# One of seven output batches moves from TensorE to GpSimd in a graph-attention and mixture-of-experts kernel

### Which function is being tuned?

```python
x = x + gat(layernorm(x))                  # first graph attention, 6250 nodes x 256, 100000 edges
y = layernorm(x)
# second graph attention (4 heads x 4 experts) gives 4 scores a node
scores = layernorm_affine(gat2(y)).reshape(M, HEADS, 4).mean(1)
topk_s, topk_i = top_k(scores, 2)
w = softmax(topk_s)
out = 0
for ei in range(4):
    g = where(topk_i == ei, w, 0.0).sum(-1)                  # the gate of this expert, per node
    hh = gelu(y @ W1[ei] + b1[ei])
    out = out + g[..., None] * (hh @ W2[ei] + b2[ei])        # the weighted sum that the change acts on
x = x + out
```

### Which lines change?

Batch 4 leaves the list of TensorE's batches. GpSimd takes it after its last gather has landed, once the gates of part 3 are there: for each half of the batch it scales the four experts' products in place by four multiplications with the gate broadcast along the row (1024 elements a partition in the first half, 768 in the second), then adds the four to x by four dependent additions. ScalarE makes no diagonals for batch 4, VectorE has no adds for it. In ScalarE's queue the store of batch 4 now stands behind that of batch 3 and ahead of that of batch 5; before, batch 5 came first.

```diff
--- before.py
+++ after.py
@@ -1754,7 +1754,7 @@
 
 
     R = 3
-    BY_PE, BY_VECTOR = (0, 1, 2, 3, 4, 6), 5
+    BY_PE, BY_POOL, BY_VECTOR = (0, 1, 2, 3, 6), 4, 5
     PAIRS = tuple((a, min(a + 2, BATCH)) for a in range(0, BATCH, 2))
     HALVES = ((0, 4), (4, BATCH))
 
@@ -1770,7 +1770,7 @@
 
         B, size = BATCH, BATCH * E * DIM
         self.batches = self.T // B
-        assert self.T % B == 0 and sorted(self.BY_PE + (self.BY_VECTOR,)) == list(range(self.batches))
+        assert self.T % B == 0 and sorted(self.BY_PE + (self.BY_POOL, self.BY_VECTOR)) == list(range(self.batches))
         assert len(banks) == 2 * len(self.PAIRS) and self.BY_VECTOR + self.R >= self.batches
         self.ring = [space[:, z * size:(z + 1) * size].rearrange("p (e t d) -> p t e d", t=B, e=E) for z in range(self.R)]
         each = E * P
@@ -1778,6 +1778,7 @@
                          for room in diagonals for a in range(0, room.shape[1] - each + 1, each)]
         self.added = {i: len(self.PAIRS) * (n + 1) for n, i in enumerate(self.BY_PE)}
         self.s_v, self.s_out, self.s_gates, self.s_weighed = sem("v"), sem("out"), sem("gates"), sem("weighed")
+        self.s_pooled, self.s_scaled = sem("pooled"), sem("scaled")
         self.s_x = [sem(f"x{i}") for i in range(self.batches)]
         self.s_diagonal, self.s_tile = sem("diagonal"), sem("tile")
         self.s_ring = [[sem(f"ring{z}_{half}") for half in range(2)] for z in range(self.R)]
@@ -1868,6 +1869,8 @@
     def store(self, a, i):
         if i == self.BY_VECTOR:
             a.wait_ge(self.s_weighed, self.E * BATCH)
+        elif i == self.BY_POOL:
+            a.wait_ge(self.s_pooled, self.E * len(self.HALVES))
         else:
             a.wait_ge(self.s_v, self.added[i])
         self.put(a, i * BATCH, (i + 1) * BATCH)
@@ -1894,6 +1897,24 @@
                     v.wait_ge(self.s_weighed, first + (e - 1) * (hi - lo) + (k - lo) + 1)
                 v.scalar_tensor_tensor(out=self.x[:, t, :], in0=self.ring[z][:, k, e, :], scalar=self.gate[:, t, e:e + 1],
                                        in1=self.x[:, t, :], op0=ALU.mult, op1=ALU.add).then_inc(self.s_weighed, 1)
+
+    def gpsimd(self, g, part):
+        i, E = self.BY_POOL, self.E
+        g.wait_ge(self.s_gates, part + 1)
+        g.wait_ge(self.s_x[i], 16)
+        for half, (lo, hi) in enumerate(self.HALVES):
+            self.brought(g, i, half)
+            at = slice(i * BATCH + lo, i * BATCH + hi)
+            for e in range(E):
+                rows = self.ring[i % self.R][:, lo:hi, e, :]
+                g.tensor_tensor(rows, rows, self.gate[:, at, e:e + 1].to_broadcast([P, hi - lo, self.DIM]), ALU.mult)\
+                    .then_inc(self.s_scaled, 1)
+            for e in range(E):
+                g.wait_ge(self.s_scaled, E * half + e + 1)
+                if e:
+                    g.wait_ge(self.s_pooled, E * half + e)
+                g.tensor_tensor(self.x[:, at, :], self.x[:, at, :], self.ring[i % self.R][:, lo:hi, e, :], ALU.add)\
+                    .then_inc(self.s_pooled, 1)
 
 
 def divide(q, v, whole, rest, quotient, spare, d):
@@ -2971,6 +2992,7 @@
                                 col.patch(g)
                             col.bring(g, t)
                         col.all_brought(g)
+                        mix.gpsimd(g, 3)
 
                     @block.vector
                     def _(v):
@@ -3033,7 +3055,6 @@
                                 mix.add(v, i)
                         mix.weigh(v, 0)
                         mix.weigh(v, 1)
-                        mix.add(v, 4)
                         mix.add(v, 6)
 
                     @block.scalar
@@ -3073,16 +3094,13 @@
                         gates.self_weights(a, 4)
                         mix.diagonals(a, 3, 3, 4, 7)
                         gates.deviations(a, 4)
-                        mix.diagonals(a, 4, 3, 0, 3)
+                        mix.store(a, 1)
                         gates.expert_weights(a, 4)
-                        mix.store(a, 1)
-                        mix.diagonals(a, 4, 3, 3, 7)
+                        mix.diagonals(a, 6, 4, 0, 7)
                         mix.store(a, 2)
-                        mix.diagonals(a, 6, 4, 0, 4)
                         mix.store(a, 3)
-                        mix.diagonals(a, 6, 4, 4, 7)
+                        mix.store(a, 4)
                         mix.store(a, 5)
-                        mix.store(a, 4)
                         mix.end(a)
 
                     @block.tensor
```

### What does the profiler show before the change?

How to read it: one execution, slowest core, us unless ns; L and a number is a source line. 1 busy time by engine, 2 the same in 40 slices (tenths; PEclk the granted TensorE clock), 3 DMA queues, 4 the chain that set the end, 5 groups by cost and what they waited for, 6 DMA issues and landing times. The chain is left out here.

```text
span 2568.6 us, 26451 instructions
## 1 busy us (share of the span) xinstructions
PE 1832.8 (71%) x7734; PEld 1422.7 (55%) x7740; DVE 1953.4 (76%) x3934; ACT 683.8 (27%) x1492; POOL 1673.6 (65%) x1747
## 2 busy tenths in 40 slices
PE   4721623546545454666675999999999999999948
PEld 3521102334434343343444777888888888878737
DVE  8887877999878788767685856777667777666767
ACT  7810001223222222131332531211111211111146
POOL 0000777777777777777762777777777777777752
PEclk9855866677777676787887989999999999999969
DMA  5121226567666666575756741222222222222289
GB/s 175 59 16 44 70 61 204 187 224 254 221 200 221 200 221 207 178 240 186 241 201 230 217 128 31 50 50 62 49 49 49 49 49 61 49 41 49 63 290 343
DMA packets 154255, 354.42 MB, mean 138 GB/s; under 512 B 55176, under 2 KB 95934, under 8 KB 144594
## 3 DMA queue, kind: packets, MB, share of 16 engines
q1 hardware_dynamic: 69169, 195.54, 21.4%
q0 software_dynamic: 68672, 120.59, 20.1%
q10 hardware_dynamic: 16324, 37.29, 3.8%
HBM read 180.24 MB, written 172.06 MB: 137 GB/s over the span
## 5 line engine op out<-in xcount | busy, mean ns | idle before, releaser
L654 POOL DMA_INDIRECT at_ring<-table,e_col x732 | 694.8, 949 | 223.1 <-issue 223.1
L2236 POOL DMA_INDIRECT at_ring<-table,at_idx x693 | 673.5, 972 | 211.2 <-issue 210.9
L2328 PE MATMUL at_psS<-at_ring,at_hot 128*128 128x260 f32 x1584 | 436.6, 439 | 92.4 <-DVEq L2434 84.5
L2328 PEld LDWEIGHTS at_psS<-at_ring,at_hot 128*128 128x128 f32 x1584 | 319.2, 218 | 201.0 <-issue 71.1
L1647 PE MATMUL ffn_psH<-xnT,ffn_space 128*128 (+1 forms) x896 | 362.5, 548 | 0.3 <-ACT ffn_space L1714 0.3
L1660 PE MATMUL ffn_psY<-ffn_space 128*128 128x256 f32 x1568 | 359.1, 381 | 0.0
L2350 ACT ACTIVATE at_ring<-at_psS 128x520 f32<-128x520 f32 (+1 forms) x432 | 238.0, 567 | 453.9 <-PE at_psS L2328 453.9
L926 DVE SCALAR_TENSOR_TENSOR pick_prod<-const_iota,pick_tile,pick_rows 128x400 f32<-128x400 f16 x292 | 171.0, 627 | 246.9 <-PE pick_rows L906 238.0
L1660 PEld LDWEIGHTS ffn_psY<-ffn_space 128*128 128x128 f32 x1568 | 299.5, 191 | 53.8 <-issue 13.4
L1714 ACT ACTIVATE ffn_space<-ffn_psH,ffn_b 128x448 f32<-128x448 f32 x224 | 129.9, 631 | 661.2 <-PE ffn_psH L1647 661.1
L1647 PEld LDWEIGHTS ffn_psH<-xnT,ffn_space 128*128 128x128 f32 x896 | 268.1, 311 | 47.8 <-issue 2.4
(11 more groups left out here) (436 smaller groups left out, 2569.8 us busy)
## 6 DMA issues: line engine op xcount, KB each, us to landing
at_sums<-at_ring SPq DMA_DIRECT2D x72, 1452.0 KB, 6.1
products<-ffn_space ACTq DMA_DIRECT2D x28, 512.0 KB
at_ring<-table,e_col POOLq DMA_INDIRECT x831, 2.8
at_sums<-at_ring SPq DMA_DIRECT2D x16, 768.0 KB, 3.3
late_space<-products SPq DMA_DIRECT2D x24, 512.0 KB, 6.2
at_ring<-table,at_idx POOLq DMA_INDIRECT x693, 2.9
products<-ffn_space ACTq DMA_DIRECT2D x28, 384.0 KB
late_space<-products SPq DMA_DIRECT2D x24, 384.0 KB, 5.5
```

The lines of the kernel that those rows point to most:

```text
L654: g.indirect_dma_start(self.ring[z][:, k, 0:TW], None, self.table, bass.IndirectOffsetOnAxis(ap=self.runs.col[:, u * U + k:u * U + k + 1], ...
L2236: g.indirect_dma_start(self.ring[z][:, k, 0:self.TW], None, self.table, bass.IndirectOffsetOnAxis(ap=self.idx[:, z, k:k + 1], axis=0)).the ...
L2328: last = pe.matmul(self.psS[at % 2][:, k - lo, 0:TW], self.hot[:, b, k, :], rows[:, b * self.SUB + k, 0:TW], start=True, stop=True)
```

### How long did it take before?

| what | value |
|---|---|
| measured, median of 3 | 2568.72 us |
| profiled execution | 2570.27 us, span 2568.6 us |
| TensorE matmul, busy share of the span | 71% |
| VectorE | 76% |
| ScalarE | 27% |
| GpSimd | 65%, nearly all in issuing indirect DMAs |
| GB/s in the last two of 40 slices | 290, 343 |
| chain that ended last, its last piece | VectorE add, 2562.64 us for 0.42 us |

### What did the forecast say?

GpSimd's batch and the stores behind it were to bound the end: start about 2527 us, 32 us of work to about 2560 us, 13 us of turns to 2573 us, stores to 2582 us; range 2562 to 2597 us.

### What happened to the run time?

The kernel now needs 0.71% more time.

The changed kernel took 2587.11 us (median of 4, 2586.45 to 2588.36) against 2568.44 us of the kernel before: ratio 1.0071, 95% interval 1.0058 to 1.0084. The profiled execution took 2587.36 us, its span is 2585.6 us, 17.0 us longer than the span of before. (The medians lie 18.7 us apart; the profiled execution of before was 1.8 us above its median.)

The account below looks back on a forecast made before the run.

Parts of the forecast that it names:

- 13 us of turns: GpSimd's batch 4 beside VectorE's last gates and weighing: engines take turns, adding about 13 us to GpSimd's end, to 2573 us.
- 9 us of stores: End of ScalarE's queue: stores of batches 5 and 6 wait behind batch 4's, about 2.7 MB, some 9 us at 343 GB/s.
- GpSimd's own time: GpSimd's 16 operations on batch 4, from about 2527 us: 32 us estimated, at least 16 us, ending about 2560 us undisturbed.
- The alternative that the prediction named: VectorE's last gates: each operation waits out a 2 us GpSimd operation, gates end near 2571 us, span near 2593 us; no chance given.
- the floor: End of the kernel without TensorE's batch 4: 2563 us at best, VectorE's work to 2557.3 us with 5.5 us behind it.
- The forecast's sum: VectorE after the last gates at 2541.1 us: adds about 2.3 us, weighing 11.16 us, adds about 2.5 us, so 2557.3 us.

### Why was the prediction right in its outcome and wrong in who pays?

**The main cause.** The kernel became slower because GpSimd's 16 tensor-tensor operations on batch 4 run beside VectorE's last gates (batches 5 and 6), and a VectorE operation with two operands in SBUF has to wait until the GpSimd operation of that kind in progress is over. Fifteen gate operations were held 1.5 us each on average, the gates took 35.2 us instead of 13.0 us, and everything behind them came later. The change took 2587.1 us against 2568.4 us of the kernel before. With GpSimd's batch left out the gates took 12.9 us and the kernel 2565.5 us, against 2570.0 us of the kernel before on the same chip. With GpSimd's operations replaced by memsets of the same elements, which read nothing and kept it busy for 27.7 us, they took 12.95 us. With its operations cut into tiles of 256 elements, the gates took 20.6 us. With GpSimd started behind the gates they took 12.9 us, and VectorE's weighing of batch 5 took 24.4 us more instead.

**The account.** The profiled execution reached the last gates 0.9 us earlier than before. The gates took 22.2 us more. From their end to the end of the span it was 23.2 us in place of 27.5 us, 4.3 us less. So 22.2 - 4.3 - 0.9 = 17.0 us, the difference of the spans.

**Direction: right; size: near, and partly by luck.** 2582 us was forecast, from 2562 to 2597 us, and 2587.1 us was measured: 18.7 us more than before, where the forecast had some 13. The forecast added 13 us of turns and 9 us of stores to GpSimd's end. Neither was paid there, and that their sum is close to the 22.2 us that the gates lost is chance.

**GpSimd's own time: right.** Twice the rate of an iota of 1016 elements in 1.144 us gave 32 us; it took 31.5 us beside the gates and 32.1 us beside the weighing. The Trainium skill (GPSIMD Engine Reference, Performance versus the Vector engine) has 4497 ns for an addition of 2048 fp32 elements, which would be an estimate of 31.5 us for these 14,336 elements. The trace agrees with the sum, turns included, and less with its parts: by the same figure an operation of 1024 elements is estimated at 2.25 us, and the additions took 2.34 to 2.50 us, the multiplications 1.89 to 1.93 us.

**The step that failed: who bears the turns.** The forecast let the two engines take turns and put the wait, 13 us (given without a working), on GpSimd, whose end at 2573 us and whose stores would then close the span. The trace shows the reverse. GpSimd ended at 2559.0 us, where it was expected without any disturbance, and VectorE bore 22.2 us. Taking turns is lopsided here: after nearly each VectorE operation of 0.2 to 0.4 us GpSimd starts one of 1.6 to 2.5 us, so VectorE waits out most of a long operation each time, while GpSimd waits out a short one. With GpSimd behind the gates, a multiplication of 1024 elements took 2.08 us beside the weighing and 1.90 us beside VectorE's adds from PSUM, a loss of 0.18 us, where a weighing operation was held 1.6 us on average. The gates are a chain of dependent steps and stand ahead of batch 6 on all other engines, so the loss was on the path. The alternative that the prediction named, each gate operation waiting out a GpSimd operation of 2 us, with gates to 2571 us and 2593 us in all, had the mechanism, and its 30 us of waits were too many. Fifteen operations were held, but for 1.5 us on average: twelve of them began 0.03 to 0.5 us after GpSimd's operation and three 0.7 to 0.8 us after it, behind operations that aren't held, and the work of the gates itself went on between GpSimd's operations and beside them.

The Trainium skill (SBUF — State Buffer, Who interferes with whom and SBUF: two separate sides) says that such a VectorE instruction contends with a GpSimd instruction that reads SBUF and not with one that only writes, and that the one behind is blocked for the whole instruction. The runs agree on all three: a gate operation of 56 elements took 1.77 us beside a multiplication, 0.22 us beside memsets, and 0.48 us beside a multiplication of one tile. That the reading makes the difference is shown only in so far as memsets, which are another kind of operation too, held nothing up.

**What the relief is worth: overrated.** The forecast put the floor at 2563 us, 6 us under the kernel before. With nobody forming batch 4 the gain was 4.5 us (2565.5 against 2570.0 us), 3.5 us if counted from the start of the last gates (37.0 against 40.5 us). The forecast's sum had VectorE's own work alone end the kernel, and that step failed: TensorE, idle for 4.7 us until the gates were there, resumed at a granted clock of 0.50, and the first 32 instructions of its last batch took 10.2 us instead of 7.1 us. VectorE's last add waited 1.03 us for TensorE. In the changed kernel, after 23.6 us of idleness, the same 32 instructions took 9.0 us.

**The stores: a term that wasn't paid.** 9 us of stores behind GpSimd's batch were forecast (2.7 MB at 343 GB/s is 7.9 us, so the working was 1 us high). In the changed kernel GpSimd was done 26.6 us before the end of the span, so its store closed nothing; the span ended 7.0 us after VectorE's last add, against 5.5 us before. Only with memsets in place of GpSimd's work did the stores that waited for GpSimd count: the memsets were done 2.7 us before the last add was, and the span ended 12.5 us after them.

### What carries over to other kernels?

Before moving elementwise work to an idle GpSimd, list what VectorE runs in the same stretch: if that is a chain of small operations with two SBUF operands on the critical path, each can cost nearly the length of a GpSimd operation, however small it is. Count the pairs that can meet and price each from the length of GpSimd's operation. In the changed kernel it was three quarters of it (15 holds of 1.5 us, GpSimd's mean being 1.9 us), with GpSimd behind the gates four fifths (15 of 1.6 us), and with GpSimd's work in tiles of 256 elements half (21 of 0.36 us against 0.6 to 0.9 us). Short pieces make the chain wait less, but GpSimd then needed 41.7 us in place of 31.6 us, and the kernel is not shown to be faster for it: its ratio to the kernel before was 1.0051 (1.0034 to 1.0068), that of the change 1.0071 (1.0058 to 1.0084). GpSimd's memsets slowed no operation of VectorE here, and beside GpSimd's additions and multiplications VectorE's reductions and its adds from PSUM kept their time.

### What did the runs show that was not expected?

The exclusion goes by whole instructions, and here it cost the engine with the shorter ones far more: with GpSimd started behind the gates the fifteen held weighing operations, 0.47 us alone, took 1.69 to 2.58 us, the longest just above GpSimd's longest operation of 2.53 us.

In the changed kernel GpSimd's multiplication by a gate broadcast along the row took 1.89 to 1.93 us for 1024 elements, its addition of two full operands 2.34 to 2.50 us, both with the turns beside them; what makes the difference wasn't tried.

Taking work off TensorE cost clock where it opened a gap. With nobody forming batch 4: 4.7 us idle ahead of the last batch, and the granted clock was 0.50 in the 5 us that followed, 0.89 in the next 5.1 us and 1.00 only then.
